# Softmax denominators in a fused transformer sandwich: the row sums of the exponentials taken by VectorE in place of ScalarE's accumulator

## The edit

ScalarE's exponential loses its accumulator and counts on the semaphore `cS` instead. VectorE waits for each slot's exponential, adds up its 1024 columns from PSUM into the column of `denpS`, and counts on `cSL`, the count for which TensorE waits before it writes the pair again.

```diff
@@ -705,15 +705,25 @@
             def _(s, hp=hp, hh=hh):
                 base_t = p.gates[("S_pmm", (hp, hh))][1] - 128
                 g0 = slot0[hh]
-                if hh == 0 and hp >= 2:
-                    g_wait(p, s, ("S_invd", (hp - 2, 1)))
                 for i in range(128):
                     if i % 2 == 0:
                         s.wait_ge(cT.h, base_t + min(i + 2, 128))
                     gg = g0 + i
                     bk = p.bank(p.slot_pair[gg] * 2, 2)
-                    cSL.inc(s.activation(bk, bk, AF.Exp, scale=0.125,
-                                         accum_out=denp[hh][:, i:i + 1]), 1)
+                    p.cS.inc(s.activation(bk, bk, AF.Exp, scale=0.125), 1)
+            g_set(p, ("S_pexpS", (hp, hh)), p.cS)
+
+            @blk.vector
+            def _(v, hp=hp, hh=hh):
+                base_s = p.gates[("S_pexpS", (hp, hh))][1] - 128
+                g0 = slot0[hh]
+                if hh == 0 and hp >= 2:
+                    g_wait(p, v, ("S_invd", (hp - 2, 1)))
+                for i in range(128):
+                    v.wait_ge(p.cS.h, base_s + i + 1)
+                    gg = g0 + i
+                    bk = p.bank(p.slot_pair[gg] * 2, 2)
+                    cSL.inc(v.reduce_sum(denp[hh][:, i:i + 1], bk, axis=AX.X), 1)
             g_set(p, ("S_pexp", (hp, hh)), cSL)
 
             @blk.vector
```

## What the kernel has to compute

```python
x = x + _layernorm(_L0_attn_ref(_layernorm(x), ...))
x = x + _layernorm(_L0_ffn_ref(_layernorm(x), ...))

def _L0_attn_ref(x, ...):                 # 16 heads of 64
    ...
    att_num = exp(einsum('bhqd,bhkd->bhqk', q_rope, k_rope) * scale)
    att_den = sum(exp(einsum('bhqd,bhkd->bhqk', q, k) * scale), axis=-1, keepdims=True)
    att = att_num / att_den
    y = einsum('bhqk,bhkd->bhqd', att, v)
    ...
```

## Where the time went without the edit

| | before |
|---|---|
| measured time, median of 2 runs | 18889.15 us (18881.82 to 18896.49) |
| time of the profiled execution | 18845.88 us |
| its span, slowest core | 18844.3 us |
| spans of the 8 cores | 18762.9 to 18844.3 us |
| granted TensorE clock, mean of a core | 0.601 to 0.605 of full speed |
| TensorE busy | 12579.6 us (67%) |
| VectorE busy | 5240.8 us (28%) |
| ScalarE busy | 6158.8 us (33%) |
| the denominators' exponentials (line 715) | 2048, 1012 ns each, from 1879.6 to 7552.0 us |

### Its profile

The page is one execution under the profiler, slowest core; times in us unless marked ns, Lnnn a source line. Parts: engine busy times, 40 slices in busy tenths (PEclk is TensorE's granted clock), DMA queues, the critical chain, the costliest instruction groups (busy, mean ns, idle before and its releaser), DMA issues.

```text
span 18844.3 us, 119070 instructions; the slowest of 8 cores (18762.9 to 18844.3 us)
## 1 busy us (share of the span) xinstructions
PE 12579.6 (67%) x32448; PEld 3069.7 (16%) x32448; DVE 5240.8 (28%) x10760; ACT 6158.8 (33%) x8472; POOL 1316.2 (7%) x2073
## 2 busy tenths in 40 slices
PE   1355889898898988933335777677633777666662
PEld 0111111111111111111111111122211111122221
DVE  1577000000000000055455332222255433132224
ACT  0000776767767677600001112222111122222220
POOL 1122000000000000000000000121200000021110
PEclk9566555555555555566565555788855555588885
DMA  8211000000000000021100000232300000022223
GB/s 105 91 46 54 1 12 1 12 12 1 12 1 11 12 1 12 4 68 58 44 20 4 3 3 3 68 83 71 82 19 12 5 3 3 18 75 68 62 65 108
DMA packets 234761, 625.86 MB, mean 33 GB/s; under 512 B 45476, under 2 KB 61446, under 8 KB 227734
## 3 DMA queue, kind: packets, MB, share of 16 engines
q0 software_dynamic: 125968, 392.23, 8.8%
q1 hardware_dynamic: 98952, 209.25, 3.6%
q10 hardware_dynamic: 9216, 16.78, 0.3%
HBM read 500.24 MB, written 201.88 MB: 37 GB/s over the span
## 4 chain that ended last, share of the span: by engine, by line
PE 50%; DVE 21%; ACT 11%; issue 8%; DMA 5%; another core or an unknown queue 2%; POOL 1%; SPq 1%; DVEq 1%; ACTq 0%; POOLq 0%
ACT psF L715 6%; PE psF L801 6%; PE psF L788 6%; PE psF L696 6%; PE psF L790 5%; DMA L_w1sb<-w1bf 4%; PE psF L1910 4%; PE psF L1520 2%; PE psF L1513 2%; PE psF L1516 2%; PE psF L1865 2%; DVE L_invloc L1569 2%; PE psF L1531 2%; PE psF L1868 2%
## 5 line engine op out<-in xcount | busy, mean ns | idle before, releaser
L825 ACT ACTIVATE attbS<-psF 128x1024 bf16<-128x1024 f32 x2048 | 2090.1, 1024 | 1020.1 <-PE psF L790 1019.4
L696 PE MATMUL psF<-hkS,hqS 64*128 64x512 bf16 x4096 | 2058.8, 605 | 425.1 <-ACT psF L715 358.1
L715 ACT ACTIVATE psF<-psF 128x1024 f32<-128x1024 f32 x2048 | 2072.6, 1012 | 226.5 <-PE psF L696 226.3
L801 PE MATMUL psF<-attbS,vpairS 128*64 128x512 bf16 x2048 | 1291.9, 631 | 148.8 <-ACT attbS L825 147.0
L804 PE MATMUL psF<-attbS,vpairS 128*64 128x512 bf16 x2048 | 1302.2, 636 | 0.0
L790 PE MATMUL psF<-hqS,hkS 64*128 64x512 bf16 x2048 | 1292.0, 631 | 0.0
L788 PE MATMUL psF<-hqS,hkS 64*128 64x512 bf16 x2048 | 1238.3, 605 | 75.4 <-DVE ybuf L851 69.6
L1865 PE MATMUL psF<-L_hb,L_w1sb 128*128 128x512 bf16 (+1 forms) x2816 | 742.6, 411 | 642.6 <-DMA L_w1sb<-w1bf 368.9
L843 DVE COPY ytmpS<-psF 128x512 f32<-128x512 f32 x64 | 44.3, 692 | 3293.0 <-PE psF L804 3293.0
L1555 ACT ACTIVATE L_attf<-psF 128x512 bf16<-128x512 f32 x960 | 560.1, 597 | 1106.7 <-PE psF L1520 1081.3
L1883 ACT ACT_TABLE_LOAD x352 | 451.6, 1283 | 1405.2 <-PE psF L1868 1405.2
(11 more groups left out here) (231 smaller groups left out, 15066.5 us busy)
## 6 DMA issues: line engine op xcount, KB each, us to landing
L_w1sb<-w1bf POOLq DMA_DIRECT2D x672, 256.0 KB, 4.1
L_finD<-scr_fA SPq DMA_DIRECT2D x128, 256.0 KB
scr_fA<-L_fm POOLq DMA_DIRECT2D x128, 256.0 KB, 3.6
L_fin<-scr_fA SPq DMA_DIRECT2D x112, 256.5 KB
w1bf<-w POOLq DMA_DIRECT2D x2, 10920.0 KB, 189.1
tm_in<-x SPq DMA_DIRECT2D x32, 512.0 KB
scr_x<-x0T POOLq DMA_DIRECT2D x64, 256.0 KB, 9.1
scr_xh<-x0T POOLq DMA_DIRECT2D x64, 256.0 KB, 3.6
```

Of the source, the lines that this page charges most:

```text
L696: ins = t.matmul(bk[:, j * 512:(j + 1) * 512], Q[64:128, qt * 128:(qt + 1) * 128], K[64:128, ks * 1024 + j * 512: ks * 1024 + (j + 1) * 51 ...
L715: cSL.inc(s.activation(bk, bk, AF.Exp, scale=0.125, accum_out=denp[hh][:, i:i + 1]), 1)
L801: t.matmul(avb[0:64, :], V[:, k2 * 128: k2 * 128 + 64], att[:, 0:512], start=(k2 == 0), stop=(k2 == 31), tile_position=(0, 0), skip_group_ ...
L825: cSL.inc(s.activation(attb[kt % 4][:, :], bk, AF.Exp, scale=0.125), 1)
```

## Forecast, written ahead of the run

The prediction took a loop of latencies in the denominators as the bound: 3.72 us for two slots against 2.37, 1.30 of the extra 1.35 counted, 1330 us. Added to 18889 this gives 20,220 us, between 19,950 and 20,420.

## On the chip

New time over old: 1.0663, so slower.

The changed kernel takes 20190.49 us (median of 11 runs, 20086.59 to 20286.57); the kernel before, in 10 runs, takes 18923.77 us (18830.06 to 19028.72). The ratio is 1.0663, with a 95% interval from 1.0629 to 1.0696: slower by 1267 us between these medians, by 1255 us if one goes by the ratio. In some executions of any kernel one die runs at a lower granted clock and the time is longer; such executions are left out of the ratios, and of the medians in the experiments. A ratio is an estimate and differs by up to 0.0013 from the quotient of the medians. The profiled execution of the changed kernel took 20106.78 us, its span is 20105.2 us.

A forecast was written before the change was run, and what follows sets the result against it.

The forecast's parts named there:

- a loop of latencies: Denominators in the first half of each head pair: TensorE, exponentials and three PSUM pairs, 2.37 us for two slots before.
- The sum's price: VectorE's reduction of 1024 PSUM columns, put into the denominators' loop: about 1.02 ns a column, estimated at 1.20 us.
- The hand-offs: Waits between engines in the denominators' loop: 0.25 us from VectorE to TensorE, 0.15 from ScalarE to VectorE.
- the 3.72 of the sum: New denominators' loop for two slots, in us: 1.11 odd slot with hand-off, 1.01 exponential, 0.15, 1.20 reduction, 0.25.
- a discount of 0.05: Denominators' loop: hand-offs may overlap listed durations, so 1.30 of the 1.35 us added per two slots was taken, 1330 us.
- The strongest way to be wrong: Denominators: slots overlap and VectorE's rate sets the pace, about 18,960 us; chances 0.02 faster, 0.03 within 2%.
- a rise of the granted clock: TensorE's clock in the denominators, expected to stay at 0.50; if it rose, half of 1.01 us returns, near 19,700 us.

## Afterwards

### Why the prediction was right

The main cause: the VectorE sum of 1024 columns was put between the exponential and the release of its PSUM pair, in a loop whose length, and no engine's rate, sets the pace. The loop went from 2.37 to 3.59 us for two slots, 1024 times, 1249 us; the whole kernel lost 1267 us (18923.77 to 20190.49). It is shown from both sides: with the sums kept but out of the release (exponentials written to SBUF) the kernel took 18889.51 us, a ratio to the kernel before of 0.9993, and with the sums kept in the release but ScalarE waiting for each slot by itself 18949.51 us, a ratio of 1.0036. That wait alone, in the kernel before, gave 18589.06 us; so with single waits in both kernels the same change cost 360 us and not 1267.

**That the stage is a loop of latencies.** The prediction said that ScalarE's wait for slots by twos lets the next odd slot begin only when the even slot ahead of it has been released, although three PSUM pairs exist. Right: the changed kernel repeats 1.11 us (odd slot to exponential), 1.11 (exponential to sum) and 1.37 (sum to next odd slot), and with the wait for single slots the round keeps its 3.59 us and carries three slots in place of two.

**The sum's price.** Estimated at 1.20 us from a reduction of 512 columns (682 ns) and a copy of 128 (291 ns); it measured 1219 ns. The line through these two shapes came nearer than doubling the nearest one (1364 ns). It ran through two different operations, so that it came so near is in part luck: it gave 1.02 ns a column, and from 512 to 1024 columns the reductions themselves give 1.05.

**The hand-offs.** These were the terms that were mis-sized. From VectorE to TensorE 0.25 us was taken from a lone copy between two heads, behind which the next head's scores began; in the loop TensorE started 1.37 us after the start of a sum of 1.22, 0.15 behind its end. From ScalarE to VectorE 0.15 was taken; the sum started 1.11 us after the start of an exponential of 1.01, 0.10 behind. So the loop is 3.59 and not the 3.72 of the sum or the 3.67 that the forecast used after a discount of 0.05 (for overlap of listed durations, while the hand-offs make up the difference), and the loss came out at 1267 us where 1330 was forecast. That the total of 20,220 us lies only 30 us from the measured time is in part luck: the kernel before took 35 us more in these runs than the 18,889 us from which the forecast started. A hand-off read between two other instructions on another path was a bound here, not a price.

**That VectorE's rate would not set the pace.** The strongest way to be wrong was that the slots overlap, at two sums of 1.20 us for two slots against a loop of 2.37, and about 18,960 us in all. That figure does not follow from these terms: 1024 x 0.03 us on 18,889 gives 18,920. The slots don't overlap so in the changed kernel (VectorE busy 2412.6 us with sums and idle for 1344.7 in front of them). They do more so once ScalarE waits for single slots, and that kernel took 18949.51 us; but its pace is the loop of 3.59 us for three slots, 1.20 a slot, and two sums in a row can start 1.13 us apart. That this time lies near 18,960 is a coincidence.

**The clock.** By the prediction, a rise of the granted clock would have given some of the loss back (a time near 19,700 us). It stayed at 0.50, the lower level of 1.2 GHz, over the whole stretch before and after, while TensorE's busy share there fell from 5024.98/5673.40 = 89% to 5025.72/6930.20 = 73%.

**Relief for ScalarE.** The accumulator reads of 0.19 us left ScalarE's stream, but ScalarE was not what filled the loop: with the accumulator and single waits it does a slot every 1.03 us, though the exponential is listed at 1.01, so most of a read lies under its neighbours. In the variant that keeps the wait for twos and has neither the accumulator nor the sum on the path (it writes the exponentials to SBUF), the round was 2.32 us against 2.37.

The Trainium skill, page "Perfetto Trace Analysis", section Identifying Performance Opportunities, says that the same gap repeating on the engine that should be saturated can mean that SBUF or PSUM is too small for the next tile. Half of this holds here: TensorE's gap of 0.33 us before and 1.45 us after did come from waiting for a PSUM pair, at every second slot, but no larger PSUM was needed to undo the loss. The same three pairs sufficed once ScalarE waited for each slot: the gap was gone in the kernel with the accumulator, and 0.31 us in three slots in the one with VectorE's sums.

### What to carry to other kernels

Before moving work to an idle engine, find out whether the stage runs at an engine's rate or at a loop's length: if each engine in a ring waits for the next and none is full, time added between a buffer's filling and its release is paid for on the clock, however idle the engine that does it (here 1.22 us more in each of 1024 rounds). The pace is the length of the loop divided by the number of buffers that really go round it (3.59 us for two slots, or for three), unless an engine is slower than that: with the accumulator and single waits a loop of 2.37 us would allow 0.79 us a slot, and ScalarE's rate made it 1.03. A consumer that waits for two buffers at once took one of three out of the ring here. Where the work has to move, let it read a copy so that the buffer's release doesn't wait for it, or mend the wait first: that alone, in the kernel before, gave 1.6%.

### What was not expected of the hardware

Two exponentials of 1006 ns in a row took 1.93 us, so the second began about 0.08 us before the first one's listed end; with accumulator reads in between (and ScalarE waiting for each slot by itself) they were 1.03 us apart. Two sums of 1219 ns in a row took 2.35 us, so they too overlap by about 0.09 us and start 1.13 apart. Listed durations of one engine overlap a little, and its rate is better read from the starts of instructions that follow one another without a wait. Many instructions in one row are no proof of that: seven sums from PSUM (8.39 us, 1.20 from start to start) and seven from SBUF (8.20 us, 1.17) ran at the pace of their loops, 3.59 us for three slots and 2.32 for two, and not at VectorE's rate.
